# Reordering VectorE's routing work, cutting the expert weight splits in halves, and contracting the projections over 128 rows

## The chip, the cores and the metric

The kernel runs on one core of a Trainium2 chip. The metric is the device time of one execution in microseconds (us). The core has five engines with instruction streams of their own: TensorE (PE, with its weight loads listed as PEld), VectorE (DVE), ScalarE (ACT), GpSimd (POOL) and SyncE (SP, which here only issues transfers). They meet at semaphores only. Each stream runs in program order, so an instruction that waits holds up everything behind it on its engine.

## The reference

32 images of 112 x 112 x 3 pixels are cut into 49 patches of 16 x 16; each patch (with four shifted copies) is normalized and projected to 192 numbers, and 32 text tokens are appended, so an image has 81 tokens of 192 numbers. Two attention blocks with 12 heads of 16 follow. The second one ends in a mixture of 8 experts with the best 2 chosen for each token.

```python
h = tok(x)                                     # (32, 49, 192)
h = concatenate([h, txt], axis=1)              # (32, 81, 192)
h = h + attention(layernorm(h))                # block 0
z = layernorm(h)                               # block 1: z goes through ffn
a = layernorm(z) * g1 + b1;  z = z + attention(a)
t = layernorm(z) * g2 + b2
top_val, top_idx = top_k(t @ gate_w.T + gate_b, 2);  score = softmax(top_val)
for e in range(8):                             # 192 -> 768 -> 192
    out += weight[e] * (gelu(t @ w1[e].T + c1[e]) @ w2[e].T + c2[e])
return h + z + out
```

## The kernel before

**Stages.** The embedding of 16 pairs of images comes first (0 to about 92 us). Then a software pipeline runs over 64 images: the 32 images of block 0, then the same 32 in block 1 (to about 850 us). Then the tokens, which the pipeline has sorted by expert into a DRAM table, go through the experts in 28 tiles of 256 rows.

**Numbers in two halves.** Values are kept as pairs of 16-bit numbers (`hi`, `lo`), and a product is built from three of the four half products: hi·hi, hi·lo, lo·hi. The 192 features are contracted in two chunks of 96 rows, so queries and keys take 6 products for each of 6 column groups (36 at L1312) and values take 6 (L1327).

**The pipeline.** `pipeline` (L373) calls `step(b, n, p, known)` on each engine. Step n works on several images at once: on PE it makes the scores of image n-2 (L1285, L1287, with the maxima subtracted), turns the attention output of image n-3 (L1300), projects queries and keys of image n (L1312), makes plain scores of image n-1 for the maxima (L1322) and its values (L1327), turns the maxima over (L1348), multiplies probabilities by values for image n-2 (L1357, L1359), turns the normalized tokens of image n+1 (L1367), and projects image n-3 (L1390). The first steps and the last are written out; the rest are loops over pairs of steps.

**Around the change on VectorE** (`step` from L996, in program order): the residual (L1009), statistics (L1032, L1034, L1051, L1053), the low half of the turned output (L1047); in block 1 the choice of experts (`experts`, L955) and the place of each token's row (`place_rows`, L970: three operations, then a wait for the rows scattered two steps ago, then five operations that write the rows' weights and addresses); then `k_low` and `q_high` (L1065, L1067), the maxima over the scores (L1070, behind `s_ps`), the halves of the values (L1075, L1077), the scaled maxima `qm` (L1081, behind `mT_ps`), the next image's operands (L1087, L1089), the attention output (L1094 to L1100) and the halves of the turned tokens `aT` (L1106, or L1111 and L1113).

**GpSimd in a step.** In block 0 four small operations finish the next image's normalization (`norm`, L590), in block 1 six do so for the routing (`root`, L616); then come four subtractions `p_lo` (L640) of 81 x 243 each, on which PE's L1357 waits. In block 1 it then waits for `slots_ready` and `rows_filled` and scatters two sets of rows (L656).

**The expert weights** are split into halves during block 0: SyncE loads both matrices of an expert (`load_expert`, L484), and between the two steps of each of 8 pairs ScalarE makes both high halves (`split`, L793) and VectorE both low halves (`split`, L1115), one after the other.

Of the kernel before, what the change touches and what calls it, by code (L numbers as in the profile page):

```python
# [67 lines left out]
ROUTE_LOADS = 11  # L68
# [20 lines left out]
def build(nc, t):  # L89

    with ExitStack() as ctx:
# [30 lines left out]
        affine_x = sb("affine_x", [KX, 2, CHUNKS])  # L122
        lower = sb("lower", [KX, 1])
# [16 lines left out]
        with ExitStack() as embedding:  # L140
# [3 lines left out]
            w_qk = tmp("w_qk", [KC, BLOCKS, CHUNKS, 2, GROUPS, 128])  # L144
            w_v = tmp("w_v", [KC, BLOCKS, CHUNKS, DIM])
# [18 lines left out]
        with ExitStack() as attention:  # L164
# [7 lines left out]
            xn = tmp("xn", [SEQ, 2, DIM])  # L172
            w_qk16 = tmp("w_qk16", [KC, BLOCKS, 2, CHUNKS, 2, GROUPS, 128], F16)
            w_v16 = tmp("w_v16", [KC, BLOCKS, 2, CHUNKS, DIM], F16)
            w_p16 = tmp("w_p16", [KC + 1, BLOCKS, 2, CHUNKS, DIM], F16)
            slot_rows = tmp("slot_rows", [128, 3])
# [11 lines left out]
            a32 = tmp("a32", [KC, CHUNKS, SEQ])  # L188
            aT = tmp("aT", [KC, 2, 2, CHUNKS, SEQ], F16)
# [159 lines left out]
        whole_in = sem("whole_in")  # L349
# [23 lines left out]
        def pipeline(eng, step, turn, split=None):  # L373
# [81 lines left out]
        def _(sp):  # L455
# [28 lines left out]
            def load_expert(e):  # L484
                sp.dma_start(w1_whole[:, :, :], t["e1"][e]).then_inc(whole_in, 16)
                sp.dma_start(w2_whole[:, :, :], t["e2"][e]).then_inc(whole_in, 16)

            load_expert(0)
            for name, tile in (("affine", affine), ("gate", w_gate), ("before", before), ("iota", iota),
                               ("region", region), ("dest", dest), ("padding", padding), ("jota", jota),  # L490
                               ("affine_x", affine_x), ("lower", lower), ("b1", b1_in)):
                sp.dma_start(tile[:], t[name]).then_inc(route_in, 16)
            with sp.Fori(1, EXPERTS) as e:
                sp.wait_ge(lo_ready, e)
                load_expert(e)

            sp.wait_ge(lo_ready, EXPERTS)
# [42 lines left out]
        def _(pool):  # L540
# [88 lines left out]
            def step(b, n, p, known):  # L629
# [51 lines left out]
        def _(act):  # L681
# [37 lines left out]

            def normalize(block, i, p):  # L720
# [7 lines left out]
                nc.scalar.activation(xn[:, p], stream[:, i, :], ACT.Identity,  # L728
# [4 lines left out]
            def step(b, n, p, known):  # L733
# [40 lines left out]
                if j is not None:  # L774
# [6 lines left out]
                    last.then_inc(rows_filled, 1)  # L781
                if image(b, n, known, -1):
                    act.wait_ge(aT_ps, count(-1))
                    src = ps_a[0:KC, 0:CHUNKS * SEQ].rearrange("k (c s) -> k c s", c=CHUNKS)
                    if image(b, n, known, -1)[0] == 0:
                        nc.scalar.copy(aT[:, 1 - p, 0], src).then_inc(aT_hi_ready, 1)
                    else:
                        for c in range(CHUNKS):
                            last = nc.scalar.activation(a32[:, c], src[:, c], ACT.Identity,  # L789
                                                        bias=affine[:, 0, 1, c:c + 1], scale=affine[:, 0, 0, c:c + 1])  # L790
                        last.then_inc(a32_ready, 1)

            def split(e):  # L793

                act.wait_ge(whole_in, e * 32 + 32)
                nc.scalar.activation(w1_parts[:, e, 0], w1_whole[:, :, :], ACT.Copy, scale=W_SCALE)
                nc.scalar.activation(w2_parts[:, e, 0], w2_whole[:, :, :], ACT.Copy, scale=W_SCALE).then_inc(hi_ready, 1)
# [5 lines left out]
            pipeline(act, step, turn, split)  # L803
# [39 lines left out]
        def _(dve):  # L843
# [126 lines left out]
            def place_rows(i, p):  # L970
# [25 lines left out]
            def step(b, n, p, known):  # L996
# [62 lines left out]
                if j is not None:  # L1059
                    experts(j, q)  # L1060
                if k is not None:
                    place_rows(k, p)
                if image(b, n, known, 1):
# [4 lines left out]
                        .then_inc(operands, 1)  # L1068
                    dve.wait_ge(s_ps, count(1))
# [8 lines left out]
                                            ALU.subtract).then_inc(v_ready, 1)  # L1078
                    dve.wait_ge(operands, count(1))
# [24 lines left out]
                if found and found[0] == 0:  # L1104
                    dve.wait_ge(aT_hi_ready, count(-1))
                    nc.vector.tensor_tensor(aT[:, q, 1], ps_a[0:KC, 0:CHUNKS * SEQ]  # L1106
                                            .rearrange("k (c s) -> k c s", c=CHUNKS),
                                            aT[:, q, 0], ALU.subtract).then_inc(aT_ready, 1)
                elif found:
# [3 lines left out]
                    nc.vector.tensor_tensor(aT[:, q, 1], a32[:, :], aT[:, q, 0], ALU.subtract).then_inc(aT_ready, 1)  # L1113

            def split(e):  # L1115

                dve.wait_ge(hi_ready, e + 1)
                for whole, parts in ((w1_whole, w1_parts), (w2_whole, w2_parts)):
                    last = nc.vector.scalar_tensor_tensor(out=parts[:, e, 1], in0=whole[:, :, :], scalar=W_SCALE,
                                                          in1=parts[:, e, 0], op0=ALU.mult, op1=ALU.subtract)  # L1120
                last.then_inc(lo_ready, 1)
# [469 lines left out]
```

## Time and profile before

| quantity | value |
|---|---|
| median of 3 runs | 1090.12 us (1088.7 to 1090.88) |
| the profiled execution | 1090.47 us |
| its span, first to last instruction | 1088.7 us |
| PE busy over the span | 868.1 us (80%) |
| DVE busy | 719.8 us (66%) |
| ACT busy | 465.2 us (43%) |
| POOL busy | 440.1 us (40%) |

The span lies 1.8 us below the time of the same execution. The busy shares are means over stages with different limits, so each stage is read by itself: the stretch tables give busy time and granted clock, and the instructions in order of time give, for each engine, when an instruction started, how long it took and what ended the idle time in front of it.

### The profile page before, as it was taken

The numbers are of one execution on the slowest core, as the hardware profiler recorded it, in microseconds if no ns is written. First come the engines' busy times: TensorE is split into PE (matmuls) and PEld (weight loads), VectorE is DVE, ScalarE is ACT, GpSimd is POOL, SyncE is SP. The second block draws the span as 40 slices with busy tenths as digits, with TensorE's granted clock in tenths as the row PEclk, the third lists the DMA queues.
The fourth block names the chain that finished last, engine by engine and source line by source line (L and its number), as shares of the span: only waits on it lengthen the run. The fifth ranks groups of instructions, "written<-read, shape, count | busy, mean of one in ns | idle before, by whom it ended". The sixth has DMA issues, their size and how long they took to land. (4 is left out here: it accounts for less than half of the span.)

```text
span 1088.7 us, 28052 instructions
## 1 busy us (share of the span) xinstructions
PE 868.1 (80%) x9980; PEld 767.4 (70%) x9980; DVE 719.8 (66%) x2341; ACT 465.2 (43%) x919; POOL 440.1 (40%) x772
## 2 busy tenths in 40 slices
PE   7863977777779997998778888778875189999994
PEld 7763866666668886887667777767764168888883
DVE  6484666666666665667777777777775456666662
ACT  1041333434333333455544455544443146666652
POOL 1022432332233336245555445555445214444443
PEclk9895555555555555555555555555555589999997
DMA  8971211111110000000000000001000524444422
GB/s 266 240 174 35 63 52 51 51 51 51 54 47 0 0 0 9 2 2 12 10 28 14 9 9 28 9 9 31 11 11 15 157 57 70 68 68 70 69 29 28
DMA packets 42558, 53.31 MB, mean 49 GB/s; under 512 B 14137, under 2 KB 34684, under 8 KB 42460
## 3 DMA queue, kind: packets, MB, share of 16 engines
q1 hardware_dynamic: 29815, 41.24, 13.3%
q0 software_dynamic: 11136, 9.55, 6.3%
q10 hardware_dynamic: 1541, 1.62, 0.5%
q8 instruction: 43, 0.70, 0.3%
q14 instruction: 23, 0.19, 0.1%
HBM read 37.65 MB, written 13.50 MB: 47 GB/s over the span
## 5 line engine op out<-in xcount | busy, mean ns | idle before, releaser
L1312 PE MATMUL ps_q<-aT,w_qk 96*128 96x81 f16 x2304 | 170.6, 271 | 2.2 <-DVE aT L1106 2.1
L1312 PEld LDWEIGHTS ps_q<-aT,w_qk 96*128 96x128 f16 x2304 | 166.1, 147 | 2.9 <-DVE aT L1106 2.9
L640 POOL TENSOR_TENSOR p_lo<-probs,p_hi 81x243 f16<-81x243 f32 x256 | 156.8, 643 | 26.7 <-ACT probs L748 26.7
L669 POOL DMA_INDIRECT out<-ys,picked x56 | 86.6, 1547 | 137.9 <-ACT ys L830 126.7
L1357 PEld LDWEIGHTS ps_v<-values,p_hi 81*81 81x81 f16 x768 | 108.4, 187 | 32.6 <-POOL p_lo L640 23.1
L1357 PE MATMUL ps_v<-values,p_hi 81*81 81x33 f16 x768 | 114.3, 232 | 18.1 <-POOL p_lo L640 14.7
L1359 PE MATMUL ps_v<-values,p_lo 81*81 81x17 f16 x768 | 113.2, 219 | 0.0
L1359 PEld LDWEIGHTS ps_v<-values,p_lo 81*81 81x81 f16 x768 | 110.6, 190 | 0.0
L1070 DVE TENSOR_REDUCE mpad<-ps_s 81x12 f32<-81x972 f32 x64 | 74.4, 1163 | 49.7 <-PE ps_s L1322 49.7
L740 ACT ACTIVATE p_hi<-ps_s 81x972 f16<-81x972 f32 x64 | 62.4, 975 | 93.1 <-PE ps_s L1287 90.6
L1195 DVE TENSOR_TENSOR hs<-h,hs 128x512 f16<-128x512 f32 x84 | 55.2, 681 | 63.0 <-ACT hs L821 63.0
L595 POOL TENSOR_TENSOR veps<-mv_x,eps 81x1 f32<-81x1 f32 x32 | 8.0, 251 | 209.3 <-DVE mv_x L1051 209.3
L1348 PE MATMUL ps_a<-ident,mpad 81*128 81x81 f32 x192 | 42.7, 360 | 60.1 <-DVE mpad L1070 60.1
L1431 PE MATMUL ps_s<-x_hi,w 128*128 128x256 f16 x336 | 85.7, 280 | 6.0 <-DVE x_both L1190 5.5
L1348 PEld LDWEIGHTS ps_a<-ident,mpad 81*128 81x128 f32 x192 | 27.1, 213 | 79.4 <-DVE mpad L1070 79.4
L1327 PE MATMUL ps_v<-w_v,aT 96*81 96x192 f16 x384 | 75.7, 367 | 0.0
L1390 PE MATMUL ps_o<-w_p,oT 97*81 97x192 f16 (+1 forms) x384 | 74.5, 365 | 0.0
L656 POOL DMA_INDIRECT routed<-rows,slot x64 | 65.3, 1020 | 18.5 <-issue 16.4
L1300 PE MATMUL ps_o<-ident,o 81*96 81x81 f32 x128 | 31.2, 347 | 51.5 <-DVE stream L1009 40.5
L619 POOL TENSOR_TENSOR veps_t<-mv_t,eps 81x1 f32<-81x1 f32 x32 | 6.0, 187 | 162.5 <-DVE mv_t L1053 162.5
L789 ACT ACTIVATE a<-ps_a,affine 96x81 f32<-96x81 f32 x64 | 23.1, 410 | 107.4 <-PE ps_a L1367 107.4
L748 ACT ACTIVATE probs<-ps_s 81x972 f32<-81x972 f32 x64 | 63.1, 986 | 0.0
(228 smaller groups left out, 2203.4 us busy)
## 6 DMA issues: line engine op xcount, KB each, us to landing
pixT<-in_pixT SPq DMA_DIRECT2D x16, 392.0 KB, 9.6
w_whole<-in_e SPq DMA_DIRECT2D x8, 768.0 KB, 4.4
pix<-in_pix SPq DMA_DIRECT2D x16, 360.0 KB
picked<-routed SPq DMA_DIRECT2D x28, 194.0 KB, 2.8
w_whole<-in_e SPq DMA_DIRECT2D x8, 576.0 KB, 5.3
w_center<-in_w_center SPq DMA_DIRECT2D x5, 576.0 KB, 6.5
out<-stream SPq DMA_DIRECT2D x4, 486.0 KB
picked<-routed SPq DMA_DIRECT2D x28, 64.0 KB, 2.5
```

The lines of the kernel that those rows point to most:

```text
L640: last = tt(p_lo[:, p, r], probs[:, r], p_hi[:, p, r], ALU.subtract)
L656: nc.gpsimd.indirect_dma_start(out=t["routed"], out_offset=bass.IndirectOffsetOnAxis(ap=slot[:, p, k:k + 1], axis=0), in_=rows[:, p, k, :] ...
L669: nc.gpsimd.indirect_dma_start(out=t["out"], out_offset=bass.IndirectOffsetOnAxis(ap=picked[:, u, s, 1:2].bitcast(U32), axis=0), in_=ys[:, ...
L748: nc.scalar.activation(probs[:, :, :, :], scores, ACT.Exp, scale=HEAD ** -0.5 / A_SCALE ** 2)\
L1070: nc.vector.tensor_reduce(mpad[:, q, :, :, HEAD].rearrange("q g r -> q r g"), ps_s[0:SEQ, :, 0:GROUPS * SEQ].rearrange("q r (g k) -> q r g ...
L1312: last = pe.matmul(ps_q[:, (a * GROUPS + g) * SEQ:(a * GROUPS + g + 1) * SEQ], w_qk16[:, found[0], w, c, a, g, :], aT[:, p, x, c, :], star ...
L1327: last = pe.matmul(ps_v[0:SEQ, 0:DIM], aT[:, q, x, c, :], w_v16[:, found[0], w, c, :], start=(i == 0), stop=(i == len(parts) - 1))
L1348: last = pe.transpose(ps_a[:, MAX_AT + gg * SEQ:MAX_AT + (gg + 1) * SEQ], mpad[:, q, gg].rearrange("q r d -> q (r d)"), ident[0:SEQ, 0:SEQ])
L1357: pe.matmul(ps_v[0:SEQ, h * AV:(h + 1) * AV], p_hi[:, p, r, g, :], values[:, p, h, :], start=True, stop=False)
L1359: last = pe.matmul(ps_v[0:SEQ, h * AV:h * AV + HEAD + 1], p_lo[:, p, r, g, :], values[:, p, h, 0:HEAD + 1], start=False, stop=True)
L1390: last = pe.matmul(ps_o[0:SEQ, 0:DIM], oT[0:k, x, c, :], w_p16[0:k, found[0], w, c, :], start=(i == 0), stop=(i == len(parts) - 1))
L1431: last = pe.matmul(bank[:, m * WIDE:(m + 1) * WIDE], w1[0:k, bass.ds(first + at, 128)], x, start=(i == 0), stop=(i == len(steps) - 1))
```

## The change

1. **VectorE's order in a step.** `k_low` and `q_high` move from behind the routing to the front of it. `place_rows` keeps its first three operations; the other five become `address_rows` and move behind the maxima and the values' halves, in front of `qm`.
2. **One expert matrix per step.** The 8 splits of two matrices between steps become 16 splits of one matrix inside steps: ScalarE's high half stands in front of its copy of the turned tokens, and VectorE's low half, one step later, stands between `q_high` and the maxima (in block 0 nothing else stands there). SyncE loads each matrix again as soon as its own low half is done. The first and the last pair of these steps are written out.
3. **Five products of 128 rows.** Of the 192 features, 128 form chunk 0; the other 64 are written twice into chunk 1 (rows 0 to 63 and 64 to 127). In the low operand of chunk 1 the upper 64 rows hold the low half and the lower 64 the high half, so that one product of 128 rows makes two half products. Queries and keys take 30 products in place of 36, values 5 in place of 6. ScalarE's normalization writes 256 columns in two operations, VectorE's low half of `aT` becomes two operations, and the weights of queries, keys and values have 128 rows in place of 96.

```diff
@@ pipeline
-            if split:
-                with eng.Fori(begin, begin + EXPERTS) as pair:
-                    step(0, pair * 2, 0, None)
-                    split(pair - begin)
-                    step(0, pair * 2 + 1, 1, None)
-                begin += EXPERTS
+            step(0, FRONT, 0, FRONT, (0, 0))
+            step(0, FRONT + 1, 1, FRONT + 1, (0, 1))
+            with eng.Fori(begin + 1, begin + EXPERTS) as pair:
+                step(0, pair * 2, 0, None, (pair - begin, 0))
+                step(0, pair * 2 + 1, 1, None, (pair - begin, 1))
+            step(0, FRONT + 2 * EXPERTS, 0, FRONT + 2 * EXPERTS, (EXPERTS, 0))
+            step(0, FRONT + 2 * EXPERTS + 1, 1, FRONT + 2 * EXPERTS + 1)
+            begin += EXPERTS + 1
@@ SyncE
+            def load_expert(e, again=False):
+                if again:
+                    sp.wait_ge(lo_ready, 2 * e - 1)
+                sp.dma_start(w1_whole[:, :, :], t["e1"][e]).then_inc(whole_in[0], 16)
+                if again:
+                    sp.wait_ge(lo_ready, 2 * e)
+                sp.dma_start(w2_whole[:, :, :], t["e2"][e]).then_inc(whole_in[1], 16)
@@ ScalarE
-                    nc.scalar.activation(xn[:, p], stream[:, i, :], ACT.Identity,
+                    nc.scalar.activation(xn[:, p, 0:KX], stream[:, i, 0:KX], ACT.Identity,
+                                         bias=nmr[:, p], scale=rstd[:, p])
+                    nc.scalar.activation(twice(xn[:, p, KX:]), again(stream[:, i, KX:]), ACT.Identity,
                                          bias=nmr[:, p], scale=rstd[:, p]).then_inc(xn_ready, 1)
...
+                if piece and not (isinstance(piece[0], int) and piece[0] == EXPERTS):
+                    e, m = piece
+                    act.wait_ge(whole_in[m], e * 16 + 16)
+                    nc.scalar.activation((w1_parts, w2_parts)[m][:, e, 0], (w1_whole, w2_whole)[m][:, :, :], ACT.Copy,
+                                         scale=W_SCALE).then_inc(hi_ready, 1)
                 if image(b, n, known, -1):
                     act.wait_ge(aT_ps, count(-1))
@@ VectorE
                 nc.vector.tensor_reduce(slot_f[:, p], placed[:, p], AX.X, ALU.add).then_inc(place_step, 1)
+
+            def address_rows(i, p):
                 if not isinstance(i, int) or i >= 2:
                     dve.wait_ge(scattered[p], 16 * (i - p))
...
-                if j is not None:
-                    experts(j, q)
-                if k is not None:
-                    place_rows(k, p)
                 if image(b, n, known, 1):
                     dve.wait_ge(parts_ready, count(1))
                     nc.vector.tensor_scalar(k_low[:, q], ...)
                     nc.vector.tensor_scalar(q_high[:, q], ...).then_inc(operands, 1)
+                if piece and not (isinstance(piece[0], int) and piece == (0, 0)):
+                    e, m = (piece[0], 0) if piece[1] else (piece[0] - 1, 1)
+                    dve.wait_ge(hi_ready, e * 2 + (m + 1))
+                    stt(out=(w1_parts, w2_parts)[m][:, e, 1], in0=(w1_whole, w2_whole)[m][:, :, :], scalar=W_SCALE,
+                        in1=(w1_parts, w2_parts)[m][:, e, 0], op0=ALU.mult, op1=ALU.subtract).then_inc(lo_ready, 1)
+                if j is not None:
+                    experts(j, q)
+                if k is not None:
+                    place_rows(k, p)
+                if image(b, n, known, 1):
                     dve.wait_ge(s_ps, count(1))
                     nc.vector.tensor_reduce(mpad[:, q, :, :, HEAD]..., AX.X, ALU.max, negate=True)
...
+                if k is not None:
+                    address_rows(k, p)
+                if image(b, n, known, 1):
                     dve.wait_ge(operands, count(1))
                     dve.wait_ge(mT_ps, count(1))
                     stt(out=qm[:, q], ...)
...
-                    nc.vector.tensor_tensor(aT[:, q, 1], a32[:, :], aT[:, q, 0], ALU.subtract).then_inc(aT_ready, 1)
+                    nc.vector.tensor_tensor(aT[:, q, 1, 0], a32[:, 0], aT[:, q, 0, 0], ALU.subtract)
+                    stt(out=aT[:, q, 1, 1], in0=aT[:, q, 0, 1], scalar=slot_rows[:, 3:4], in1=a32[:, 1],
+                        op0=ALU.mult, op1=ALU.add).then_inc(aT_ready, 1)
@@ TensorE
+            full = ((0, 0, 0, KX), (0, 1, 0, KX), (1, 0, 0, KX), (0, 1, 1, KX), (1, 0, 1, TOP_K))
...
-                            for i, (w, x, c) in enumerate(parts):
+                            for i, (w, x, c, k) in enumerate(full):
                                 last = pe.matmul(ps_q[:, (a * GROUPS + g) * SEQ:(a * GROUPS + g + 1) * SEQ],
-                                                 w_qk16[:, found[0], w, c, a, g, :], aT[:, p, x, c, :],
+                                                 w_qk16[0:k, found[0], w, c, a, g, :], aT[0:k, p, x, c, :],
...
-                    for i, (x, w, c) in enumerate(parts):
+                    for i, (w, x, c, k) in enumerate(full):
```

## Rows read from the trace of the kernel before

**Rows 1.** Stretch table, the first steps of block 1: us, engines' busy, clock, DMA.
```profile
430.00:483.00 53.00, 49.67 (x638) 43.15 (x636) 33.90 (x110) 26.00 (x54) 21.47 (x46) 0.50 0.01 2
```

**Rows 2.** Instructions in order of time, one block 0 step without split.
```profile
386.16 0.31 PE L1285 MATMUL ps_s<-q_both,hi 32*81 32x81 f16 x4
...
388.08 0.32 DVE L1047 TENSOR_TENSOR oT<-ps_o,oT 96x162 f16<-96x162 f32 x1 [0.43 <-ACT oT L743]
...
388.71 0.27 DVE L1067 TENSOR_SCALAR q_high<-hi,slot_rows 128x243 f16<-128x243 f16 x1
388.91 0.54 POOL L596 TENSOR_TENSOR rstd<-veps,half 81x1 f32<-81x1 f32 x1
389.52 0.19 POOL L597 TENSOR_TENSOR veps<-mv_x,rstd 81x1 f32<-81x1 f32 x1
...
389.93 2.45 POOL L640 TENSOR_TENSOR p_lo<-probs,p_hi 81x243 f16<-81x243 f32 x4
390.25 1.17 DVE L1070 TENSOR_REDUCE mpad<-ps_s 81x12 f32<-81x972 f32 x1 [1.27 <-PE ps_s L1322]
...
392.44 0.26 PE L1357 MATMUL ps_v<-values,p_hi 81*81 81x33 f16 x1 [0.30 <-POOL p_lo L640]
...
395.52 0.31 PE L1285 MATMUL ps_s<-q_both,hi 32*81 32x81 f16 x4
```

**Rows 3.** The same view: the splits of the first and last expert.
```profile
154.54 1.76 DVE L1119 SCALAR_TENSOR_TENSOR w<-w_whole,w 128x1536 f32 x1 [1.89 <-ACT w L797]
...
314.89 0.29 ACT L786 CAST aT<-ps_a 96x162 f16<-96x162 f32 x1 [3.56 <-PE ps_a L1367]
315.08 1.48 ACT L796 ACTIVATE w<-w_whole 128x1536 f32 x1
...
317.88 3.03 DVE L1119 SCALAR_TENSOR_TENSOR w<-w_whole,w 128x1536 f32 x2 [1.87 <-ACT w L797]
```

**Rows 4.** The same view: one block 1 step with routing.
```profile
701.18 0.31 PE L1285 MATMUL ps_s<-q_both,hi 32*81 32x81 f16 x4
...
702.49 2.67 PE L1312 MATMUL ps_q<-aT,w_qk 96*128 96x81 f16 x36
...
703.95 0.58 POOL L621 TENSOR_TENSOR rstd_s<-veps_t,half 81x1 f32<-81x1 f32 x1
...
704.30 0.17 DVE L965 TENSOR_TENSOR mask<-iota,chosen 81x16 f32<-81x16 f32 x1
...
704.79 0.17 DVE L977 TENSOR_REDUCE slot_f<-placed 81x2 f32<-81x16 f32 x1
...
705.31 2.46 POOL L640 TENSOR_TENSOR p_lo<-probs,p_hi 81x243 f16<-81x243 f32 x4
...
706.50 0.74 DVE L1065 TENSOR_SCALAR k_low<-k_low,slot_rows 128x243 f16<-128x243 f16 x1
...
708.98 0.67 PE L1348 MATMUL ps_a<-ident,mpad 81*128 81x81 f32 x3 [2.07 <-DVE mpad L1070]
...
709.73 0.23 PE L1357 MATMUL ps_v<-values,p_hi 81*81 81x33 f16 x1
...
713.81 0.31 PE L1285 MATMUL ps_s<-q_both,hi 32*81 32x81 f16 x4
```

**Rows 5.** The same view: VectorE and GpSimd at the embedding's end, GpSimd later.
```profile
72.38 3.09 POOL L575 TENSOR_TENSOR w_qk<-w_qk 96x1536 f16<-96x1536 f32 x1
72.72 2.96 DVE L927 SCALAR_TENSOR_TENSOR raw<-colsum,stat,raw 98x192 f32<-98x192 f32 x1
75.43 1.02 POOL L575 TENSOR_TENSOR w_v<-w_v 96x384 f16<-96x384 f32 x1
...
111.90 0.91 POOL L575 TENSOR_TENSOR w_v<-w_v 96x384 f16<-96x384 f32 x1
```

**Rows 6.** The page: transfer rate in 40 slices of 27.2 us each.
```profile
GB/s 266 240 174 35 63 52 51 51 51 51 54 47 0 0 0 9 2 2 12 10 28 14 9 9 28 9 9 31 11 11 15 157 57 70 68 68 70 69 29 28
```

**Rows 7.** The page's DMA issues: transfer, queue, count, size, us to landing.
```profile
w_whole<-in_e SPq DMA_DIRECT2D x8, 768.0 KB, 4.4
```

More of the change, by code:

```diff
@@ L67 @@
 CONSTS = 6
-ROUTE_LOADS = 11
+ROUTE_LOADS = 12
 SLOTS = 8
@@ L348, in build @@
         b2_in = sem("b2_in")
-        whole_in = sem("whole_in")
+        whole_in = [sem(f"whole_in{k}") for k in range(2)]
         hi_ready = sem("hi_ready")
@@ L371, in build, with pipeline @@
         block = ctx.enter_context(nc.Block())
-        def pipeline(eng, step, turn, split=None):
+        def pipeline(eng, step, turn):
             for n in range(-1, FRONT):
@@ L627, in root, with step @@
                 tt(rstd_t[:, i], rstd_s[:, p], ones[0:SEQ, 0:1], ALU.mult).then_inc(kept, 1)
-            def step(b, n, p, known):
+            def step(b, n, p, known, piece=None):
                 count = lambda lag: b * IMAGES + n - lag + 1
@@ L731, in normalize, with step @@
                                      bias=nmr_b[:, i], scale=rstd_b[:, i]).then_inc(inner_ready, 1)
-            def step(b, n, p, known):
+            def step(b, n, p, known, piece=None):
                 count = lambda lag: b * IMAGES + n - lag + 1
@@ L801, in turn @@
                 nc.scalar.activation(b1_16[:, 0], b1_in[:, :], ACT.Copy, scale=W_SCALE).then_inc(b1_hi_ready, 1)
-            pipeline(act, step, turn, split)
+            pipeline(act, step, turn)
             act.wait_ge(tables, 1)
@@ L994, in _, with step @@
             dve.wait_ge(consts, CONSTS)
-            def step(b, n, p, known):
+            def step(b, n, p, known, piece=None):
                 q = 1 - p
@@ L1112, in step @@
                     dve.wait_ge(aT_hi_ready, count(-1))
-                    nc.vector.tensor_tensor(aT[:, q, 1], a32[:, :], aT[:, q, 0], ALU.subtract).then_inc(aT_ready, 1)
[L1115 to L1121, printed above, removed]
+                    nc.vector.tensor_tensor(aT[:, q, 1, 0], a32[:, 0], aT[:, q, 0, 0], ALU.subtract)
+                    stt(out=aT[:, q, 1, 1], in0=aT[:, q, 0, 1], scalar=slot_rows[:, 3:4], in1=a32[:, 1],
+                        op0=ALU.mult, op1=ALU.add).then_inc(aT_ready, 1)
             def turn():
@@ L1127, in turn @@
                                                op0=ALU.mult, op1=ALU.subtract).then_inc(b1_ready, 1)
-            pipeline(dve, step, turn, split)
+            pipeline(dve, step, turn)
             count = [0]
@@ L1276, in _, with step @@
             parts = [(w, x, c) for c in range(CHUNKS) for w in range(2) for x in range(2 - w)]
-            def step(b, n, p, known):
+            full = ((0, 0, 0, KX), (0, 1, 0, KX), (1, 0, 0, KX), (0, 1, 1, KX), (1, 0, 1, TOP_K))
+            def step(b, n, p, known, piece=None):
                 q = 1 - p
@@ L1557, in _inputs @@
     arrays["affine_x"] = np.stack([doubled(np.asarray(inputs[f"L0_ffn_ln2_{x}"])[:, None])[..., 0] for x in "gb"], 1)
+    arrays["affine_a"] = np.stack([doubled(np.asarray(inputs[f"L0_ffn_ln1_{x}"])[:, None])[..., 0] for x in "gb"], 1)
     arrays["lower"] = -(np.arange(KX) >= TOP_K).astype(f)[:, None]
```

69 lines of the change are left out of this document (34 added, 35 removed).

## Prediction, made before the changed kernel was run

> **What bounds the kernel now.** I read the stretch tables first, to see where the 1090.47 us of the profiled execution lie (0.35 us above the median shown): 92 us of embedding, some 760 us of attention pipeline, 240 us of experts. Only the first two are touched. PE is 94% busy in the first steps of block 1 with its clock at 0.50, the lower level of 1.2 GHz, so a PE that gets denser by this change need not leave that level [rows 1]; I take 1.2 GHz for the whole pipeline. Busy shares don't say what a step waits for, so I then read single steps in order of time.
>
> In a plain step of block 0 (9.36 us from score product to score product) PE stands idle until POOL's p_lo is done: p_lo ends at 389.93 + 2.45 = 392.38, and L1357 starts at 392.44 [rows 2]. The chain behind that is: scores, two ScalarE passes, DVE's oT, statistics, POOL's four normalization operations, p_lo. No product of queries or keys is in it. In a pair of steps with a split, DVE waits 1.87 us for ScalarE's high halves and then works 3.03 us on the low ones, with the residual L1009 and all else of the next step behind them. The first and the last such split are 163.34 us apart, seven periods of 23.33 us [rows 3], 4.6 us above two plain steps.
>
> In a routing step of block 1 (12.63 us) the wait is another one: PE idles 2.07 us in front of L1348, for the maxima on DVE. p_lo has ended at 707.77 and L1357 starts only at 709.73 [rows 4]. So there DVE sets the pace: 2.4 us after slot_f's end at 704.96 go to addresses, k_low and q_high before the maxima begin (they last 1.17 us and end 0.05 us before L1348 starts, so they began at 707.76). Part of it is a jam: k_low takes 0.74 us while p_lo runs, where its sister q_high took 0.27 us with POOL on small operations [rows 2, 4].
>
> **The order on DVE, block 1.** In the new order k_low and q_high run right behind the statistics, before p_lo starts; they cost about 0.45 us there (two operations like q_high's 0.27, overlapping a little [rows 2]). The expert choice and the first three placing operations move back by that, so slot_f ends near 704.96 + 0.45 = 705.41. The scores come earlier: of 36 products in 2.67 us, six go, 0.43 us [rows 4], so DVE no longer waits for them. Maxima 705.41 to 706.57 (1.17 us [rows 2]), L1348 then 0.05 + 0.67 us to 707.3, the values' halves meanwhile. PE could multiply by the values from about 707.36. But now p_lo is late next: 705.31 + 2.46 = 707.77, and k_low and q_high, now beside POOL's first small operations, may hold it up by some 0.07 us. L1357 starts near 707.90 in place of 709.73: 1.83 us per step. From L1357 to the next step's start PE needs 4.08 us as before [rows 4], so the step goes to 10.8 us. This counts for the steps that have both routing and maxima, n = 6 to 32 of block 1, 27 steps: **-49.4 us**. From both sides: if POOL didn't hold it, 709.73 - 707.36 = 2.37 us (-64); if two of the moved operations still fall under a p_lo instruction and wait 0.6 us each (2.46 / 4), the maxima end 1.2 us later and L1357 starts at about 708.5, 1.2 us (-32).
>
> The five address operations now stand in front of qm, q_both and k_low of the next image, and PE waits for qm before it turns the next tokens. They took from 704.96 to 706.50, 1.5 us, jammed [rows 4]. Starting at 707.2 they end by 708.7, qm by 709.1; PE needs it after its 24 products by the values, at 707.90 + 1.7 = 709.6 (an estimate: 24 at the 2.67 / 36 = 0.07 us of L1312 [rows 4]). Covered by 0.5 us; without that cover each 0.1 us costs 2.7 us in all. POOL's scatters wait for the addresses, some 1.7 us later than before in absolute time; POOL is idle after them, so this costs nothing.
>
> **The split, one matrix per step, block 0.** ScalarE's half (1.48 us for the larger) goes into the 3.56 us that it idles before the aT copy [rows 3]: nothing. Without that cover it would push DVE's aT by its length. DVE's half, 1.76 us for w1 and 3.03 - 1.76 = 1.27 us for w2 [rows 3], stands where DVE idles 1.27 us before the maxima [rows 2]. If DVE's idle time were all that matters, w1 would run from 388.98 to 390.74 and push the maxima by 0.49 us, of which L1357 sees about 0.25 us; w2 would fit.
>
> POOL matters too. L927, a DVE operation with two inputs in SBUF, took 2.96 us while POOL subtracted w_qk, and ended 0.2 us after it (75.68 against 75.47); POOL's next subtraction, under way as L927 ended, took 1.02 us, the same one later 0.91 us [rows 5]. So such operations exclude each other, and the new DVE piece is one: both its inputs lie in SBUF. It starts at 388.98, in the middle of POOL's root L596, and the next POOL operation, L597 at 389.52 [rows 2], would find the interface taken until 390.74 (w1) or 390.25 (w2). I take that: 1.22 + 0.05 and 0.73 + 0.05 us later, 2.05 us per pair, all of it on p_lo's chain. A pair then takes 2 x 9.36 + 2.05 = 20.8 in place of 23.33 us, for 8 pairs **-20.5 us**. Lower bound of the cost: no exclusion, 0.25 us per pair (-34.9). Upper bound: the piece must first wait for L596 to end at 389.45, then POOL waits to 391.21 and 390.72, 2.9 us per pair (-13.7).
>
> The Trainium skill ("SBUF — State Buffer", Who interferes with whom) says that a VectorE instruction with two SBUF inputs and a GpSimd instruction that reads SBUF lock each other out for the whole instruction, whichever starts first. It speaks against this piece's place; taken to the letter it gives the upper bound above. The trace bears it out for long operations [rows 5] but not for small ones: L965, also with two SBUF inputs, ran its 0.17 us wholly inside POOL's 0.58 us root L621 [rows 4]. So I choose the middle.
>
> **Five products of 128 rows.** In block 0 the 0.43 us fall into PE's wait for p_lo, and the sixth value product ends under the maxima: nothing. Without POOL as the bound they would be worth up to 0.43 us a step. There are four to five such steps at the block boundary (block 1 images without normalization on POOL): **-1 us** (0 to -2). The extra aT operation on DVE (81 columns, under 0.27 us) delays the residual, but DVE then waits 0.43 us for ScalarE [rows 2]. The second normalization pass goes into ScalarE's 3.56 us [rows 3].
>
> The weights of queries, keys and values grow by 32 rows of 1920 floats for two blocks: 491 KB in the embedding, where the rate is 266, 240 and 174 GB/s in the first three slices, 227 in the mean [rows 6]: **+2.2 us** if transfers set the pace there, 0 if not. I take it, since the rate stays high until the pixels are in.
>
> Sum: 1090.5 - 49.4 - 20.5 - 1 + 2.2 = **1022 us**.
>
> **Rivals.** *No exclusion in block 0*: the piece runs beside POOL as the maxima do now. For it: L965 beside L621. Against: rows 5. 1022 - 14.4 = 1007 us. *Exclusion to the letter*: 1022 + 6.8 = 1029 us. *The wait moves to qm*: the address operations, still jammed under p_lo and behind the values, end later than 709.2, and PE waits for qm where it waited for the maxima. For it: 0.5 us of cover only. At 0.6 us of gain lost per step, 1022 + 16 = 1038 us. It would eat all of block 1's gain only from 1.83 us on, so it isn't enough for a slower kernel.
>
> *Slower*: the matrices come late. Each load is asked for when its low half is done, some 10 us ahead of ScalarE's use one step later, and ScalarE waits for it in front of the aT copy, so PE's next queries stand behind it. A load lands in 4.4 us [rows 7], so there are 5 us to spare, and 3.56 us of idle time behind them. To be slower than before, each of 14 loads would have to cost 68 / 14 = 4.9 us: a landing of over 18 us. From there on the time is above 1092 us.
>
> **How the numbers follow.** Chances: forecast 0.50, no exclusion 0.15, exclusion to the letter 0.20, qm 0.10, late matrices 0.05. The forecast's own range is 1010 to 1035, from block 1's 1.4 to 2.2 us. Bounds of both terms together give 1090 - 64 - 35 = 993 and 1090 - 32 - 14 + 2 = 1046; the tails beyond 1002 and 1044 hold under 2 in 10. About 0.2% (2.2 us) is what a measurement of this kernel can tell from no change, going by the spread of three runs. Faster 0.95, same 0.01, slower 0.04, the last two from the late matrices.
>
> **What would show it.** In block 1: steps of 10.8 us; L1348 without its 2 us wait; L1357 waiting for p_lo; k_low at 0.3 us. In block 0: pairs of 20.8 us; L597 about 1.2 and 0.8 us later in turn after a piece; plain steps still 9.36 us. 30 products at L1312 in about 2.24 us. The prediction is wrong if p_lo slips further in block 1 behind the new order, if PE waits for qm, if the clock leaves 0.50 in the pipeline, or if the piece and POOL don't meet.

## The result and the profile after

The changed kernel takes 1060.8 us (median of 4, 1059.03 to 1061.64) against 1090.4 us before (4 runs): a ratio of 0.9729, 95% interval 0.9712 to 0.9746. The forecast was 1022 us with a range of 1002 to 1044, so the direction was right and the size was not: of 68 us forecast, 30 came. The profiled execution took 1059.03 us, 1057.2 of them span.

To see where the rest went, I took the starts of VectorE's `qm` operation (one per image and block, 64 in all) from the instructions in order of time and compared stretches between the same two images. The last two columns are experiments that come below.

| stretch, in us | before | changed | first two parts alone | all three parts, every product over 128 rows |
|---|---|---|---|---|
| start to first qm | 105.72 | 106.97 | 105.23 | 105.23 |
| 5 plain steps, block 0 | 43.33 | 47.22 | 43.36 | 41.45 |
| 16 steps, all but the edges of the splits | 186.70 | 176.79 | 174.30 | 176.45 |
| 9 steps, plain but for the first | 84.84 | 91.05 | 86.44 | 82.98 |
| 7 steps at the block boundary | 75.29 | 77.27 | 74.34 | 73.96 |
| 26 steps, block 1 | 325.24 | 292.24 | 280.80 | 265.81 |
| rest | 267.58 | 265.66 | 265.53 | 267.92 |

Plain steps of block 0, on which the change was to have no effect, became longer: 10.01 instead of 9.36 us. Such a step of the changed kernel (L1335 are the products for queries and keys, L1350 those for values, L646 is p_lo, L1094 the maxima, L1380 the products by the values):

```profile
375.99 3.49 PE L1335 MATMUL ps_q<-aT,w_qk 128*128 128x81 f16 x30
...
378.86 2.45 POOL L646 TENSOR_TENSOR p_lo<-probs,p_hi 81x243 f16<-81x243 f32 x4
...
379.78 1.17 PE L1350 MATMUL ps_v<-w_v,aT 128*81 128x192 f16 x5
379.90 1.17 DVE L1094 TENSOR_REDUCE mpad<-ps_s 81x12 f32<-81x972 f32 x1 [2.04 <-PE ps_s L1345]
...
381.88 0.22 PE L1380 MATMUL ps_v<-values,p_hi 81*81 81x33 f16 x1
```

Thirty products take 3.49 us where 36 took 2.67 [rows 4]; VectorE now waits 2.04 us for PE before the maxima, against 1.27 [rows 2]; and p_lo, done at 381.31, has ended 0.57 us before L1380 starts. PE has become the bound of the plain step. The groups of L1335, kept apart by shape (busy us, mean ns of one | idle before them), say where the time goes:

```profile
L1335 PE MATMUL ps_q<-aT,w_qk 128*128 128x81 f16 x1536 | 176.5, 267 | 2.5 <-DVE aT L1134 2.5
L1335 PE MATMUL ps_q<-aT,w_qk 64*128 64x81 f16 x384 | 94.5, 246 | 0.0
L1335 PEld LDWEIGHTS ps_q<-aT,w_qk 128*128 128x128 f16 x1536 | 111.2, 131 | 28.0 <-DVE aT L1134 3.1
L1335 PEld LDWEIGHTS ps_q<-aT,w_qk 64*128 64x128 f16 x384 | 38.8, 101 | 46.9
```

A fifth of the products, those of 64 rows, holds a third of the busy time counted by shape (94.5 of 271 us; the shapes overlap in time, and together they cover 223.4). None of them is long in itself: 246 ns in the mean, against 267 with 128 rows. But ahead of each, the weight load stands idle for 46.9 / 384 = 0.12 us in the mean, with no releaser named. One group at full resolution, the same view:

```profile
375.99 0.48 PE L1335 MATMUL ps_q<-aT,w_qk 128*128 128x81 f16 x4
376.13 0.15 PEld L1335 LDWEIGHTS ps_q<-aT,w_qk 128*128 128x128 f16 x1
376.40 0.10 PEld L1335 LDWEIGHTS ps_q<-aT,w_qk 64*128 64x128 f16 x1
376.40 0.25 PE L1335 MATMUL ps_q<-aT,w_qk 64*128 64x81 f16 x1
376.57 0.10 PEld L1335 LDWEIGHTS ps_q<-aT,w_qk 128*128 128x128 f16 x1
```

Four products of 128 rows start within 0.2 us, each load beside the product before it. Then the load of the 64 rows begins at 376.40, well after its predecessor's (376.13 to 376.28), as the four products come to their end. The next load of 128 rows begins only at 376.57, behind most of the 64-row product. A group lasts 376.57 - 375.99 = 0.58 us; six of them are the 3.49.

In block 1 the wait that was to go is gone, and PE is the bound there too. One step (L1078 and L1080 are k_low and q_high), and the stretch tables of [rows 1]'s stretch (columns as there) and of 27 steps of block 1 (us, PE busy, clock, DMA share, GB/s):

```profile
560.62 3.49 PE L1335 MATMUL ps_q<-aT,w_qk 128*128 128x81 f16 x30
561.69 0.34 DVE L1078 TENSOR_SCALAR k_low<-k_low,slot_rows 128x243 f16<-128x243 f16 x1
561.94 0.27 DVE L1080 TENSOR_SCALAR q_high<-hi,slot_rows 128x243 f16<-128x243 f16 x1
...
563.53 2.45 POOL L646 TENSOR_TENSOR p_lo<-probs,p_hi 81x243 f16<-81x243 f32 x4
...
564.54 1.17 DVE L1094 TENSOR_REDUCE mpad<-ps_s 81x12 f32<-81x972 f32 x1 [1.02 <-PE ps_s L1345]
...
566.51 0.23 PE L1380 MATMUL ps_v<-values,p_hi 81*81 81x33 f16 x1
```

```profile
430.00:483.00 53.00, 50.13 (x561) 37.91 (x558) 30.97 (x100) 24.25 (x51) 18.38 (x37) 0.50 0.01 2
...
483.00:791.00 308.00, 294.52 (x3195) 0.50 0.05 16
```

k_low takes 0.34 instead of 0.74 us [rows 4], as forecast, but the maxima wait 1.02 us for PE, and L1380 starts 0.53 us after p_lo's end (565.98). PE is busy for 294.52 of 308 us; the step is 11.24 us in the mean, not 10.8.

The splits, two steps of one pair, the second half of w1 and of w2 (L1086 is VectorE's half, L601 POOL's first normalization operation):

```profile
270.78 2.12 POOL L601 TENSOR_TENSOR veps<-mv_x,eps 81x1 f32<-81x1 f32 x1 [5.67 <-DVE mv_x L1068]
271.11 1.75 DVE L1086 SCALAR_TENSOR_TENSOR w<-w_whole,w 128x1536 f32 x1
...
282.03 1.72 POOL L601 TENSOR_TENSOR veps<-mv_x,eps 81x1 f32<-81x1 f32 x1 [5.57 <-DVE mv_x L1068]
282.36 1.34 DVE L1086 SCALAR_TENSOR_TENSOR w<-w_whole,w 128x1152 f32 x1
```

The exclusion that the forecast took from [rows 5] is there, in both steps: L601, 0.3 us in a plain step, ends 0.04 to 0.05 us after VectorE's piece. But the operation that is held is the one that by the profile's times is already under way when the piece starts, not the next one.

The page's transfer rate in 40 slices of 26.4 us, against [rows 6]. With the wider weights the second slice moves 267 GB/s in place of 240 and the third 183 in place of 174, so part of the added bytes takes no added time:

```profile
GB/s 270 267 183 35 63 3 54 82 52 72 54 52 1 2 0 2 9 2 3 15 10 31 12 10 31 12 10 27 16 11 22 176 51 71 69 63 70 71 28 27
```

### The profile page after: what moved, and what is told of

It reads as the page before. It is cut to its first block and busy times, and to the rows that moved or that the text cites. A ratio compares the mean times of both kernels' runs of the same rounds, so it can differ in the third digit from the quotient of the medians.

```text
span 1057.2 us, 27245 instructions
## 1 busy us (share of the span) xinstructions
PE 918.1 (87%) x9532; PEld 739.2 (70%) x9532; DVE 681.2 (64%) x2405; ACT 489.4 (46%) x983; POOL 473.7 (45%) x772
## 5 line engine op out<-in xcount | busy, mean ns | idle before, releaser
L1335 PE MATMUL ps_q<-aT,w_qk 128*128 128x81 f16 (+1 forms) x1920 | 223.4, 263 | 2.5 <-DVE aT L1134 2.5
L1335 PEld LDWEIGHTS ps_q<-aT,w_qk 128*128 128x128 f16 (+1 forms) x1920 | 150.0, 125 | 74.9 <-DVE aT L1134 3.1
L646 POOL TENSOR_TENSOR p_lo<-probs,p_hi 81x243 f16<-81x243 f32 x256 | 156.9, 642 | 29.6 <-ACT probs L764 29.6
L1380 PE MATMUL ps_v<-values,p_hi 81*81 81x33 f16 x768 | 114.2, 232 | 28.6 <-POOL p_lo L646 24.8
L1380 PEld LDWEIGHTS ps_v<-values,p_hi 81*81 81x81 f16 x768 | 108.5, 187 | 43.0 <-POOL p_lo L646 30.0
L1094 DVE TENSOR_REDUCE mpad<-ps_s 81x12 f32<-81x972 f32 x64 | 74.7, 1168 | 80.6 <-PE ps_s L1345 80.6
L601 POOL TENSOR_TENSOR veps<-mv_x,eps 81x1 f32<-81x1 f32 x32 | 34.7, 1084 | 183.5 <-DVE mv_x L1068 183.5
L662 POOL DMA_INDIRECT routed<-rows,slot x64 | 68.6, 1072 | 18.6 <-issue 16.5
L1350 PE MATMUL ps_v<-w_v,aT 128*81 128x192 f16 (+1 forms) x320 | 75.1, 371 | 0.0
L830 ACT ACTIVATE h<-ps_s 128x512 f32<-128x512 f32 x84 | 49.2, 586 | 24.2 <-PE ps_s L1454 24.2
L1413 PEld LDWEIGHTS ps_o<-w_p,oT 97*81 97x81 f16 (+1 forms) x384 | 59.7, 191 | 0.0
L1350 PEld LDWEIGHTS ps_v<-w_v,aT 128*81 128x81 f16 (+1 forms) x320 | 43.2, 169 | 21.8 <-issue 16.7
L836 ACT CAST hs<-h 128x512 f16<-128x512 f32 x84 | 52.0, 618 | 7.5 <-ACT h L830 0.8
L737 ACT ACTIVATE xn<-stream,nmr,rstd 81x128 f32 (+1 forms) x32 | 15.8, 493 | 84.5 <-POOL nmr L604 84.5
```

The source lines that it names most:

```text
L646: last = tt(p_lo[:, p, r], probs[:, r], p_hi[:, p, r], ALU.subtract)
L662: nc.gpsimd.indirect_dma_start(out=t["routed"], out_offset=bass.IndirectOffsetOnAxis(ap=slot[:, p, k:k + 1], axis=0), in_=rows[:, p, k, :] ...
L1094: nc.vector.tensor_reduce(mpad[:, q, :, :, HEAD].rearrange("q g r -> q r g"), ps_s[0:SEQ, :, 0:GROUPS * SEQ].rearrange("q r (g k) -> q r g ...
L1335: last = pe.matmul(ps_q[:, (a * GROUPS + g) * SEQ:(a * GROUPS + g + 1) * SEQ], w_qk16[0:k, found[0], w, c, a, g, :], aT[0:k, p, x, c, :], ...
L1350: last = pe.matmul(ps_v[0:SEQ, 0:DIM], aT[0:k, q, x, c, :], w_v16[0:k, found[0], w, c, :], start=(i == 0), stop=(i == len(full) - 1))
L1380: pe.matmul(ps_v[0:SEQ, h * AV:(h + 1) * AV], p_hi[:, p, r, g, :], values[:, p, h, :], start=True, stop=False)
```

## The experiments

My theory after the trace: the 64-row products are what is missing, because each change between 128 and 64 rows makes the next weight load wait for the products under way. Rivals: products of 128 rows are slow in themselves, or the order and the splits bring less than they were counted for.

**Five products, all over 128 rows.** Rows 64 to 127 of the low weights' second chunk are set to zero once, so that the extra rows add nothing.

```diff
-            full = (..., (0, 1, 1, KX), (1, 0, 1, TOP_K))
+            full = (..., (0, 1, 1, KX), (1, 0, 1, KX))
...
+                for low in (w_qk16, w_v16):
+                    nc.vector.memset(low[TOP_K:KX, block, 1, 1], 0.0)
```

> The changed kernel, but the fifth product of each group also runs over 128 rows: the low weights' lower 64 rows of the second chunk are set to zero, so the extra rows add nothing. Theory (each change between 128-row and 64-row products makes the next weights load only after the products under way have ended): without 64-row products the 30 products of L1335 take about 30 x 0.07 to 0.075 = 2.1 to 2.3 us instead of 3.49, a plain step of block 0 goes back from 10.01 to about 9.36 us, a step of block 1 from 11.3 to about 10.8 us, and the whole to 1020 to 1026 us. Rival (128-row products with 128 weight columns are themselves slow, or another cost of the change is what is missing): 30 products still take 3.0 us or more, steps stay at 10.0 and 11.3 us, the whole stays at 1055 to 1061 us.

Measured: 1015.61 us (1012.03 to 1016.40), ratio 0.9308 [0.9282, 0.9334]. The thirty products:

```profile
516.26 2.26 PE L1344 MATMUL ps_q<-aT,w_qk 128*128 128x81 f16 x30
```

The theory holds; more arithmetic on each fifth product saves 45 us. Yet the whole is 4 to 10 us below the theory's own figure: part of the 45 us comes from something else, which a later experiment takes up.

**96 rows, and 65 rows, in the fifth product.** The same kernel with another number in the last place:

```diff
-            full = (..., (1, 0, 1, KX))
+            full = (..., (1, 0, 1, KC))          # 96; in the other kernel TOP_K + 1, 65
```

> As the run with five 128-row products, but the fifth runs over 96 rows. If any change in the number of rows costs the weights' early load, it times like the changed kernel: 30 products in about 3.5 us, about 1060 us. If only a product that fits into half of the array's rows (64) does, it times like 128 rows: about 2.2 us for the 30 products, 1020 to 1026 us.

> Five products with 128 rows in four of them and 65 in the fifth (the extra row multiplies zeros). If the weights' early load is lost only for a product that uses no more than half of the array's rows, 30 products take about 2.26 us and the whole 1015 to 1019 us, as with 96 and 128 rows. If a small number of rows is what costs, gradually, it stays near the 64-row kernel: about 3.5 us and 1060 us.

Measured: 1018.34 us, ratio 0.9349 [0.9313, 0.9385] with 96 rows; 1018.23 us, ratio 0.9344 [0.9326, 0.9361] with 65. The 30 products take 2.26 us in both, as with 128 rows. With 65 rows the fifth product's weight load no longer stands idle, where with 64 it did for 46.9 us in all:

```profile
L1344 PEld LDWEIGHTS ps_q<-aT,w_qk 65*128 65x128 f16 x384 | 56.4, 147 | 0.0
```

One row more than 64 is enough. It isn't the change of row count that costs, nor a count of about half, but products of 64 rows standing among products of 128. (Fewer than 64 wasn't run.)

The Trainium skill ("TensorEngine Tiling (Array Packing)", Key Properties) has a rule that fits: it says that "Changing tiling mode (not just tile) drains the TensorE", and the page lists 64-row tiles as a mode of their own. The traces agree with it, if a plain product over 64 rows counts as that mode, which is my inference: both switches of a group show as late loads, and 65 rows show none. The price is 0.58 - 5 x 0.07 = 0.23 us per group; over the 30 products of queries and keys it is 3.49 - 2.26 = 1.23 us per step.

**The first two parts alone**, six products of 96 rows as before, and **the order alone**:

```diff
-            full = ((0, 0, 0, KX), (0, 1, 0, KX), (1, 0, 0, KX), (0, 1, 1, KX), (1, 0, 1, TOP_K))
...
-                            for i, (w, x, c, k) in enumerate(full):
+                            for i, (w, x, c) in enumerate(parts):
```

> Parts one and two of the change alone (order on VectorE, one matrix per step); queries, keys and values in six products of 96 rows as before. Theory (the five products are the step that failed): 36 products in 2.67 us, plain steps of block 0 at 9.36 us, split pairs at about 20.9 us, block 1 at 10.8 to 10.9 us per step, and 1020 to 1024 us in all. Rival (the order and the split bring less than they were counted for, and the products are a by-product): above 1040 us.

> Part one of the change alone: the maxima stand in front of the rows' addresses and the low parts of keys and queries in front of the choice of experts; splits and products as before. Theory: steps of block 1 at 10.8 us instead of 12.63, so 27 x 1.83 = 49 us less: about 1041 us, the split pairs of block 0 still at 23.3 us. Rival (part of block 1's gain comes from the other two parts): 1050 us or more.

Measured: order alone 1044.0 us, ratio 0.9572 [0.9546, 0.9597]; with the splits 1032.92 us, ratio 0.9478 [0.9454, 0.9501]. The order brings 46.9 us of the 49.4 forecast; its steps of block 1 last 10.79 us in the mean. A step of the kernel with both parts has the bound that the forecast gave it, p_lo:

```profile
567.32 2.45 POOL L645 TENSOR_TENSOR p_lo<-probs,p_hi 81x243 f16<-81x243 f32 x4
...
567.53 1.17 DVE L1083 TENSOR_REDUCE mpad<-ps_s 81x12 f32<-81x972 f32 x1 [0.16 <-PE ps_s L1330]
...
569.83 0.26 PE L1365 MATMUL ps_v<-values,p_hi 81*81 81x33 f16 x1 [0.41 <-POOL p_lo L645]
```

The splits bring 11.1 us instead of 20.5: a pair takes 10.66 + 11.24 = 21.9 us, not 20.8. Against both kinds of expectation, then: the products are the largest miss, and the splits are a second one. The lines of one pair in the kernel with both parts (L600 and L601 are POOL's first two normalization operations there):

```profile
209.70 1.73 POOL L600 TENSOR_TENSOR veps<-mv_x,eps 81x1 f32<-81x1 f32 x1 [5.55 <-DVE mv_x L1057]
210.02 1.35 DVE L1075 SCALAR_TENSOR_TENSOR w<-w_whole,w 128x1152 f32 x1
...
220.63 0.30 POOL L600 TENSOR_TENSOR veps<-mv_x,eps 81x1 f32<-81x1 f32 x1 [5.64 <-DVE mv_x L1057]
220.96 1.75 DVE L1075 SCALAR_TENSOR_TENSOR w<-w_whole,w 128x1536 f32 x1
221.01 2.09 POOL L601 TENSOR_TENSOR rstd<-veps,half 81x1 f32<-81x1 f32 x1
```

In one step the first operation is caught (1.73 instead of 0.31 us), in the other the second (2.09 instead of 0.53): 1.42 + 1.56 = 2.98 us per pair, nearly the two pieces' whole 3.10.

**The piece moved.** VectorE's half goes behind the next image's q_both and k_low, where VectorE waits for the products by the values and POOL ends p_lo; once with six products of 96 rows, once with five of 128.

```diff
-                if piece and ...:                      # behind q_high, ahead of the maxima
-                    stt(out=(w1_parts, w2_parts)[m][:, e, 1], ...)
...
+                if piece and ...:                      # behind k_low, ahead of the reciprocal
+                    stt(out=(w1_parts, w2_parts)[m][:, e, 1], ...)
                 if image(b, n, known, 2):
                     dve.wait_ge(av_ps, count(2))
```

> Parts one and two with six products of 96 rows (1032.9 us), but VectorE's half of the split stands behind the next image's q_both and k_low, in front of the sums' reciprocal, where VectorE idles 2.3 us and POOL is at the end of p_lo. Theory (a pair costs 21.9 instead of 18.75 us because the whole piece holds up POOL's first normalization operations): the pair goes to 18.8 to 19.3 us, so 8 x 2.6 to 3.1 = 21 to 25 us less, 1008 to 1012 us. Rival (the pair is long for another reason, ScalarE's half or the loads): 1030 us or more. A collision with p_lo's last operation instead would show as p_lo longer than 2.45 us and leave part of the cost: about 1020 us.

> The same late piece in the kernel with five products of 128 rows (1015.6 us). There a pair takes about 22.2 us and two plain steps 17.9. Theory: pairs go to about 18.5 us, 8 x 3.7 = 30 us less, 985 us; if TensorE's granted clock falls back to 0.50 in block 0 instead, pairs of 19 us: about 990 us. Rival (something else holds the pair): 1012 us or more.

Measured: 1012.37 us, ratio 0.9288 [0.9272, 0.9304] with 96 rows, so 20.6 us less than before the move; 986.32 us, ratio 0.9059 [0.9035, 0.9082] with 128 rows, 29.3 us less. Pairs of the first are 19.5 us. POOL's operations are short again:

```profile
211.38 0.31 POOL L600 TENSOR_TENSOR veps<-mv_x,eps 81x1 f32<-81x1 f32 x1 [5.73 <-DVE mv_x L1057]
211.76 0.53 POOL L601 TENSOR_TENSOR rstd<-veps,half 81x1 f32<-81x1 f32 x1
...
212.78 2.45 POOL L645 TENSOR_TENSOR p_lo<-probs,p_hi 81x243 f16<-81x243 f32 x4
...
216.33 1.75 DVE L1105 SCALAR_TENSOR_TENSOR w<-w_whole,w 128x1536 f32 x1
```

That the place, and not ScalarE's half or the loads, was the price of the pair is shown: the same pieces cost 0.7 us a pair here (19.5 against 18.8 for two plain steps), not 3. The new place isn't quite free: the products that VectorE's next operation needs ended at 217.14, and it starts behind the piece at 218.00. The kernel with both is the fastest of all, 986.32 us, 74 us below the changed kernel.

**The splits alone, and the five products alone** (64 rows, as in the change):

```diff
+                if piece and ...:                      # splits alone: old routing order, old products
+                    stt(out=(w1_parts, w2_parts)[m][:, e, 1], ...)
```

> Part two alone: one matrix per step, VectorE's half between q_high and the maxima; order in block 1 and products as before. From the runs with and without the splits (1044.0 and 1032.9 us) pairs of 21.9 in place of 23.3 us: 8 x 1.4 = 11 us less, about 1079 us. The forecast on record had 20.5 us less, 1070 us.

> Part three of the change alone, with its 64-row products: order on VectorE and splits as before. Theory (the 64-row products cost TensorE about 0.8 us per step over six products of 96 rows): plain steps of block 0 go from 9.36 to about 10.0 us, in block 1 about 1 us disappears in the 2.07 us that TensorE waits for the maxima, so the whole grows by 10 to 20 us: 1100 to 1110 us. Rival (the products cost something only together with the other parts): 1088 to 1093 us.

Measured: the products alone 1109.11 us, ratio 1.0166 [1.0141, 1.0190]: slower, by 19 us. Beside the other two parts they cost 27.9 us (1060.8 - 1032.9), and the two sums are made up differently. Beside the others the products add 2.5 us in the 16 steps of the splits and 11.4 us in block 1. Alone they add 11.5 us in those 16 steps (186.70 to 198.17), while block 1 gets 6.4 us shorter (325.24 to 318.89): there the maxima hide them, and the alternation described next helps.

The splits alone gave 1070.46 us, ratio 0.9833 [0.9801, 0.9865]: 19.6 us less, close to the forecast's 20.5 and not to my 11. It is the forecast's number by luck. The 16 steps of the splits shrink by 12.5 us (186.70 to 174.20), just as with the order; another 7.1 us come in block 1 (325.24 to 318.10), which this part doesn't touch. Two successive steps there, in this kernel:

```profile
689.43 0.15 DVE L990 CAST slot<-slot_f 81x2 uint32<-81x2 f32 x1
689.45 2.45 POOL L645 TENSOR_TENSOR p_lo<-probs,p_hi 81x243 f16<-81x243 f32 x4
...
691.30 1.16 DVE L1080 TENSOR_REDUCE mpad<-ps_s 81x12 f32<-81x972 f32 x1
...
701.38 2.45 POOL L645 TENSOR_TENSOR p_lo<-probs,p_hi 81x243 f16<-81x243 f32 x4
701.43 0.62 DVE L990 CAST slot<-slot_f 81x2 uint32<-81x2 f32 x1
...
703.83 1.16 DVE L1080 TENSOR_REDUCE mpad<-ps_s 81x12 f32<-81x972 f32 x1
```

In the first the cast starts 0.02 us ahead of p_lo and takes 0.15 us, in the second 0.05 us behind it and takes 0.62; the maxima follow 1.85 and 2.45 us after p_lo's start. Steps alternate, 12.03 and 12.53 us; before they were 12.63 and 12.53. Which side of p_lo the cast falls on is settled by hundredths of a microsecond, and the change's order takes the cast away from there. In the kernel before, the cast starts 0.05 us behind p_lo in step after step, and ahead of it only in the last three. With the products alone the steps alternate as here (12.05 and 12.57 us). So some 6 to 7 us hang on a small shift, and either of these parts brings it. This gain therefore doesn't add to the order's: 46.9 + 19.6 - 19.1 would be 47 us, and 30 were measured.

**Why 128 rows beat six products of 96.** The kernel with 128 rows is 17.3 us faster than the one with six products of 96. Its mean granted clock is 0.687, the other's 0.629. To find out why, I ran five products of 128 rows alone, and two kernels that separate the number of products from their rows: one leaves out the sixth product of 96 rows (the low part of the second chunk), the other does the last product of 128 rows twice.

```diff
+            five = parts[:-1]                          # five of 96 rows
...
-            full = (..., (1, 0, 1, KX))
+            full = (..., (1, 0, 1, KX), (1, 0, 1, KX)) # six of 128 rows
```

> Part three alone with 128 rows in all five products; order and splits as before. At a granted clock of 0.50 the saved products lie in TensorE's waits, for p_lo in block 0 and for the maxima in block 1: 1086 to 1092 us, as the forecast's third term said. If the granted clock rises to 1.00 in stretches, as in the run with all three parts and 128 rows, plain steps of block 0 go to 8.9 us and the whole to 1060 to 1080 us; then the gain of 17 us of that run over the 96-row products belongs to the clock and to no step's work.

> Parts one and two with products of 96 rows, but only five of the six per group: the last one (of the second chunk's low parts) is left out for queries, keys and values. It asks why 128 rows beat six products of 96 rows by 17 us. If fewer products alone let TensorE's granted clock rise to 1.00 in stretches: steps of block 1 partly at 9.5 us, plain steps of block 0 at 8.9 us, 1013 to 1019 us. If the 128 rows do it: clock at 0.50, steps at 10.8 and 9.36 us, 1030 to 1034 us.

> Five products of 128 rows and the last of them once more, so 36 products of 128 rows for queries and keys and six for values; the last term is counted twice. If the number of products holds the clock down: 0.50 throughout and 1030 to 1034 us. If the rows decide: clock at 1.00 in stretches, 1013 to 1020 us.

Measured: 128 rows alone 1072.74 us, ratio 0.9830 [0.9802, 0.9858]; five of 96 rows 1030.92 us, ratio 0.9447 [0.9426, 0.9467]; six of 128 rows 1013.19 us, ratio 0.9294 [0.9258, 0.9330]. Fewer products bring 2 us; the rows bring 17 to 20, with no fewer products (the rows here stand for the whole layout: the turned tokens and the weights have 128 rows with them). 128 rows alone don't give the price of the clock: of their 17.4 us, 7.6 come in block 1 (325.24 to 317.67), where the cast falls ahead of p_lo in every other step as above. Stretch tables of one step each (us, PE busy, clock), of five products of 96 rows and then of six of 128 rows:

```profile
352.25:361.75 9.50, 8.29 (x108) 0.50 0.00 1
```

```profile
341.94:350.50 8.56, 6.42 (x115) 0.80 0.01 3
```

And the kernel with all three parts and five products of 128 rows: stretches of 1 us, then two whole steps; and from the instructions in order of time, in two steps with one between them, the first product by the values and the transposes behind the 24 of them (L1399):

```profile
500.00:501.00 1.00, 0.97 (x14) 0.50 0.00 0
...
520.00:521.00 1.00, 0.58 (x5) 1.00 0.00 0
...
522.00:523.00 1.00, 1.00 (x26) 1.00 0.00 0
523.00:524.00 1.00, 1.00 (x12) 0.70 0.00 0
...
542.21:551.72 9.51, 8.05 (x120) 0.59 0.05 13
551.72:562.48 10.76, 9.63 (x121) 0.50 0.04 12
```

```profile
500.03 0.25 PE L1389 MATMUL ps_v<-values,p_hi 81*81 81x33 f16 x1 [0.72 <-POOL p_lo L647]
...
501.74 0.51 PE L1399 MATMUL ps_a<-ident,xn 81*128 81x81 f32 x2
...
521.68 0.21 PE L1389 MATMUL ps_v<-values,p_hi 81*81 81x33 f16 x1 [0.95 <-POOL p_lo L647]
...
522.65 0.34 PE L1399 MATMUL ps_a<-ident,xn 81*128 81x81 f32 x2
```

With 128 rows the clock rises at times to 1.00, the level of 2.4 GHz, here at 520 while PE works through a step, and falls again in the slice from 523. In that stretch the 24 products by the values take 0.97 instead of 1.71 us. Steps that get such a stretch in the right place last 9.5 us; the one shown where the clock stays at 0.50 throughout lasts 10.76 us, as long as the steps of the 96-row kernel. Over 26 steps of block 1 in this trace, the 12 in which the clock was above 0.9 in the first 1.7 us of the products by the values last 9.2 to 9.6 us, and the 14 in which it was 0.50 then last 10.8 to 10.9, even where it rose elsewhere in the step. So the saved products themselves are worth almost nothing, as forecast, and the gain is the clock's. Of the 45 us between the changed kernel and this one, 27.9 take back the loss to the 64-row products, and the rest comes in this way. Why products of 128 rows raise it isn't shown.

## Why the prediction was wrong, point by point

- **Five products of 128 rows, forecast -1 us: the step that failed.** It priced all thirty at 0.07 us. That holds for 128 rows (2.26 us, forecast 2.24) but not for the 64-row product among them: 3.49 us. The cover named, PE's wait for p_lo, is gone with that, and the part costs 27.9 us beside the other two. The forecast read the fifth product's rows only as work saved; no row before showed 64- and 128-row products side by side in one accumulation, and the bounds (0 to -2 us) had no loss in them.
- **The splits, forecast -20.5 us, measured -11.1 on top of the order.** The mechanism was right and its size wrong: 2.98 us per pair instead of 2.05. The forecast let POOL's root run out beside the piece and charged only the operation behind it. In fact the piece also catches an operation that by the profile's times has started before it: it lasts until the piece's end (in the changed kernel the first operation in both steps, with the old products the first in one and the second in the other). The rival *exclusion to the letter* had the price right (2.9 us) with another order of events: the piece doesn't wait for POOL, POOL waits for the piece. The Trainium skill ("SBUF — State Buffer", Who interferes with whom) lets the instruction that was issued first block the other for its whole length. That the lock lasts for a whole instruction agrees with the trace, where L601 ends 0.05 us after the piece. Which one comes first, the profile's starts don't settle: L601 starts 0.33 us ahead of the piece and is the one held, 2.12 us, but at its usual 0.3 us it would have ended about as the piece begins. The casts beside p_lo fit the rule: 0.15 us when 0.02 us ahead, 0.62 when 0.05 us behind.
- **The order in block 1, forecast -49.4 us, measured -46.9.** Steps of 10.8 us, no wait for the maxima, k_low at 0.3 us, p_lo next: all as forecast once the products are the old ones. The 2.5 us less lie in the number of 12.63: the steps before alternate, 12.53 and 12.63, and the last are 12.03 and less, 12.51 in the mean.
- **The embedding, forecast +2.2 us.** First qm 1.25 us later in the changed kernel; in the experiments with the wider weights it came between 104.6 and 109.6 us, with the narrower ones between 104.2 and 105.7. The term is small and not settled.
- **The clock, forecast 0.50 in the whole pipeline.** True of the changed kernel, by [rows 1] and its counterpart.
- *Late matrices* and *the wait moves to qm* didn't happen: the matrices land in 4.2 and 3.8 us by the page of the changed kernel, and no wait of ScalarE or PE names them; PE waits for qm once, 0.7 us.

Two slips in the working change nothing in the forecast: from slot_f's end at 704.96 to the maxima at 707.76 it is 2.80 us, not 2.4; and 1090 - 64 - 35 is 991, which becomes 993 only with the embedding's 2.

With the terms as measured, 1090.4 - 46.9 - 11.1 + 27.9 = 1060.3 us. That this meets the 1060.8 us proves nothing: the three terms are the differences along one chain of kernels, from the one before by the order alone and the first two parts to the changed one. Added to the kernel before in another order, the parts cost other amounts, as the runs of single parts show. What stays open is why the clock rises with 128 rows. Collecting the 64-row products of a step in one place behind the others wasn't tried.

## What to carry to other kernels

Cost a product by its neighbours as well as by itself: before a product's rows are cut to 64 in a stream of longer ones, look for the loads that will no longer run ahead, and pad with zeros if the stream allows it. A long VectorE operation with two SBUF inputs belongs where GpSimd has nothing under way, not where VectorE merely idles. And test parts alone and together: 19.6 us of one part alone were 12.5 of its own and 7.1 from a coin that fell well elsewhere.

## What the runs showed of the hardware

- A 64-row product among 128-row ones at a granted clock of 0.50: its load starts about 0.2 us late and the next one about 0.1, and the loads behind catch up a little: 0.23 us per group. With 65, 96 and 128 rows products start 0.07 us apart (30 in 2.26 us).
- A GpSimd operation on 81 single values, by the profile started 0.3 us ahead of a VectorE operation with two SBUF inputs, lasted until that one's end (2.12 us instead of 0.3).
- A VectorE cast of 81 x 2 values took 0.15 us when it started 0.02 us ahead of a GpSimd subtraction, and 0.62 us when it started 0.05 us behind it.
- Six products of 128 rows per group cost no more than five, and less than five of 96 (1013.2, 1015.6 and 1030.9 us), through the granted clock (mean 0.703, 0.687 and 0.630).
